# Low halves of the attention probabilities in one operation per head pair, with the late values stacked anew

## Chip, cores, metric

One Trainium2 chip, all 8 cores. Each core runs the same program on its own 4 of the 32 batch items, and nothing is exchanged between cores. The metric is the device time of the slowest core, in microseconds (us).

## What is computed

Two blocks, one after the other, on x of 32 x 64 x 512: cross-attention to a context of 128 tokens, self-attention, and a feed-forward part, each behind a layer norm and with a residual. The change touches the two cross-attentions (16 heads of 96, later 32 heads of 128, 4 key/value heads in both):

```python
hidden = jnp.concatenate([context, latents], axis=1)      # 128 + 64 = 192 keys
q, k, v = latents @ Wq, hidden @ Wk, hidden @ Wv
attn = softmax(einsum('bkgqd,bksd->bkgqs', q, k) * scale) # per item: heads x 64 x 192
out = einsum('bkgqs,bksd->bkgqd', attn, v) @ Wo
```

## The kernel before, in words

Every fp32 number that goes into a matrix product is held as two bf16 halves, a high half HI (the rounded value) and a low half LO (the rest), and a product is three passes: HI by HI, HI by LO, LO by HI. ScalarE writes HI, then VectorE writes LO as "value minus HI". Weights come by DMA into `stage` (fp32); a "split" makes their halves, HI by VectorE (L992) or ScalarE (L860) and LO mostly by GpSimd (L831).

A planner writes one list of jobs, and each engine walks this list in order, so what stands on an engine's queue is fixed. A job that fills one of the two projection banks is written by TensorE, then read by ScalarE (L861 to L865) and by VectorE (L1020 to L1027); TensorE may fill a bank again only when `proj_free` says that VectorE is done with the one two before.

Cross-attention runs in units: a unit U is one key/value head, one item, and four heads, that is two head pairs i. There are 16 units in the first cross-attention (X0) and 32 in the second (X1). A unit goes through these jobs, those of neighbouring units interleaved:

- `s` (TensorE): scores, 192 per row and pair; `sm` (VectorE, L1033): row maximum; `sx` (ScalarE, L871): exponentials into `probs` in fp32
- `n` (VectorE, L1037): reciprocal of the row sum; `ph` (ScalarE, L880): HI of the normalised probabilities
- `pl` (VectorE, L1042): their LO, in four operations, for each pair one of 128 columns (context keys) and one of 64 (late keys)
- `t` (TensorE, L1282): six 128x128 transposes of `halves`, which waits for `pl`; `te` (ScalarE, L886) copies them out to `pT`
- `p` (TensorE, L1293 to L1296): five matmuls, values by turned blocks; `pe` (ScalarE L890, VectorE L1049): halves of the result, for the output projection

`halves` holds three blocks of 128 per pair: block 0 is HI of the 128 context keys, block 1 is HI of the 64 late keys beside LO of the 64 late keys, block 2 is LO of the context keys. The value matmuls are HI values by block 0, HI values by block 2, LO values by block 0, late HI values (stored twice, in partitions 0 to 63 and 64 to 127) by block 1, and late LO values by the first 64 rows of block 1.

The values come from jobs `vc` (values of the context, one per item, 4 in each cross-attention) and `vl` (late values, one per two items). For `vc` ScalarE makes one operation over 128 partitions; for `vl` it makes four over 64 partitions (two items, two copies). In X0 `vc/0`, `vl/0`, `vc/1`, `vc/2`, `vl/1` and `vc/3` are spread over the first units. In X1 `vc/0` lies in the softmax of the first self-attention (tokens FIRST), `vc/1` at its end, `vc/2` behind the feed-forward part, and `vc/3` ahead of the first unit.

Of the kernel before, what the change touches and what calls it, by code (L numbers as in the profile page):

```python
# [19 lines left out]
ALU = mybir.AluOpType  # L20
# [4 lines left out]
P = 128  # L25
BATCH, L, D, S = 32, 64, 512, 128
GB = BATCH // CORES
# [4 lines left out]
KV = 4  # L32
KEYS = S + L
EPS = 1e-5
HI, LO = 0, 1
# [71 lines left out]
X0, X1 = Cross(0, 0, 16, 96), Cross(1, 3, 32, 128)  # L107
# [371 lines left out]
def build_program():  # L479
# [19 lines left out]
    with ExitStack() as ctx:  # L499
# [27 lines left out]
        halves = sb("halves", [P, 2, 6, P], BF16)  # L527
        maskb = sb("maskb", [P, L], BF16)
        small = sb("small", [P, 96])
        k1T = sb("k1T", [P, 2, KV, GB, KEYS], BF16)  # L530
        v1 = sb("v1", [P, 2, GB, KV * X1.hd], BF16)
        vl1 = sb("vl1", [P, 2, GB, KV * X1.hd], BF16)
# [21 lines left out]
        negmax, rowsum, rinv = [col(2) for _ in range(2)], [col(2) for _ in range(2)], [col(2) for _ in range(2)]  # L554
# [27 lines left out]
        cv = Carve()  # L582
        probs, pT = cv([2, 2, KEYS], F32), cv([2, 6, P])
# [4 lines left out]
        cv = Carve(after)  # L588
        att1 = cv([2, 2, 8, TOK])
        free = cv.at  # L590
        q1 = cv([2, 2, GB, 8, L])
        queries, atts = {X0: q0, X1: q1}, {X0: att0, X1: att1}
        keysT, values, late_values = {X0: k0T, X1: k1T}, {X0: v0, X1: v1}, {X0: vl0, X1: vl1}

# [2 lines left out]
        cv = Carve(after)  # L597
        sc, spT = cv([SLOTS, GROUPS // 2, L], F32), cv([2, 2, KC, 2, P])
        cv = Carve(free)
# [5 lines left out]

        cv = Carve(0, k1T[:, :].rearrange("p s v b k -> p (s v b k)"))
        hT, h32 = cv([2, 8, TOK]), cv([2, 512], F32)
        cv = Carve(0, vl1[:, :].rearrange("p s b d -> p (s b d)"))
        fT, eT = cv([2, 2, TOK]), cv([2, 2, TOK])
        cv = Carve(after)  # L610
        routed, y32, yc = cv([NT, D], F32), cv([NT, D], F32), cv([NT, D], F32)
# [2 lines left out]
        cv = Carve(0, k1T[:, :].rearrange("p s v b k -> p (s v b k)"))  # L614
        zn, zq, gl = (cv([NT, D], F32) for _ in range(3))
        cv = Carve(0, v1[:, :].rearrange("p s b d -> p (s b d)"))
# [30 lines left out]
        def fill_views(j, part):  # L647

            ps, c = proj[j.F % 2], j.c
            if j.kind == "kc":  # L650
                return unpacked(c, ps.rearrange("p (b t) -> p b t", b=GB), j.kv, lambda rows, kv: keysT[c][rows, part, kv, :, 0:S])
            if j.kind == "kl":
                return [view for i in range(pair_size(j))
                        for view in unpacked(c, ps[:, i * TOK:(i + 1) * TOK].rearrange("p (b t) -> p b t", b=GB), 2 * j.pair + i,
                                             lambda rows, kv: keysT[c][rows, part, kv, :, S:KEYS])]
            if j.kind == "vc":
                return [(ps[:, 0:KV * c.hd], values[c][:, part, j.b, :])]
            if j.kind == "vl":

                return [(ps[64 * b:64 * b + 64, 0:KV * c.hd], late_values[c][64 * i:64 * i + 64, part, 2 * j.t + b, :])  # L660
                        for i in range(2 if part == HI else 1) for b in range(2)]
            if j.kind == "q":
                return unpacked(c, ps[:, 0:TOK].rearrange("p (b t) -> p b t", b=GB), j.h, lambda rows, h: queries[c][rows, j.kv % 2, part, :, h, :])
            if j.kind == "xt":
                return [(ps.rearrange("p (k t) -> p k t", k=KC), xT[:, part, :, j.t * P:(j.t + 1) * P])]
            if j.kind == "ap":
                return [(ps[:, 0:KC * L].rearrange("p (k t) -> p k t", k=KC), satt[:, part, :, j.b * L:(j.b + 1) * L])]
            dst = fT if j.kind == "f" else eT
            return [(ps[:, 0:2 * P].rearrange("p (k t) -> p k t", k=2), dst[:, part, :, j.t * P:(j.t + 1) * P])]
# [36 lines left out]
        def split_probs(j, i):  # L706

            return halves[:, j.U % 2, 3 * i:3 * i + 3].rearrange("p n k -> p (n k)")[:, 0:KEYS]

        def low_probs(j, i, late):  # L710

            return halves[:, j.U % 2, 3 * i + 1, L:P] if late else halves[:, j.U % 2, 3 * i + 2, :]

        def turned_unit(j, block):

            return pT[:, j.U % 2].rearrange("p (i n) k -> p i n k", i=2)[:, :, block, :]
# [50 lines left out]
        whole = {}  # L767
# [23 lines left out]
        block = ctx.enter_context(nc.Block())  # L791
# [192 lines left out]
        def _(dve):  # L984
            for j in steps:
                k = j.kind
# [51 lines left out]
                elif k == "pl":  # L1038
                    dve.wait_ge(sm["p_hi"], j.U + 1)
                    for i in range(2):  # L1040
                        for late, keys in ((False, slice(0, S)), (True, slice(S, KEYS))):
                            ins = dve.scalar_tensor_tensor(out=low_probs(j, i, late), in0=probs[:, j.U % 2, i, keys], scalar=rinv[j.U % 2][:, i:i + 1],  # L1042
                                                           in1=split_probs(j, i)[:, keys], op0=ALU.mult, op1=ALU.subtract)
                    ins.then_inc(sm["p_ok"], 1)
                elif k == "pe":
                    dve.wait_ge(sm["pv_hi"], j.U + 1)
# [113 lines left out]
                elif k == "wclamp":  # L1160

                    w = staged(chunks["tern"])
# [39 lines left out]
        def _(pe):  # L1202
# [8 lines left out]
            for j in jobs:  # L1211
# [72 lines left out]
                elif k == "p":  # L1284
# [4 lines left out]
                    pe.wait_ge(sm["proj_free"], max(ready[c.stage, "vc", j.b], ready[c.stage, "vl", j.b // 2]))  # L1289
                    heads = slice(j.kv * hd, (j.kv + 1) * hd)  # L1290
                    out = pv[0:hd, at:at + 4 * L]
                    for n, (s, block) in enumerate(((HI, 0), (HI, 2), (LO, 0))):
                        pe.matmul(out, values[c][:, s, j.b, heads], turned_unit(j, block), start=n == 0, stop=False, skip_group_check=True)  # L1293

                    pe.matmul(out, late_values[c][:, HI, j.b, heads], turned_unit(j, 1), start=False, stop=False, skip_group_check=True)
                    mm = pe.matmul(out, late_values[c][0:L, LO, j.b, heads], turned_unit(j, 1)[0:L], start=False, stop=True, skip_group_check=True)  # L1296
# [232 lines left out]
```

## Time and profile before

| | |
|---|---|
| runs | 511.52, 514.41, 538.28 us; median 514.41 us |
| profiled execution | 512.31 us, of which the slowest core's span is 510.7 us |
| spans of the 8 cores | 505.8 to 510.7 us |
| TensorE | 399.0 us busy, 78% |
| VectorE | 329.6 us busy, 65%, 817 instructions |
| ScalarE | 272.8 us busy, 53%, 872 instructions |
| GpSimd | 200.5 us busy, 39% |

The stages of the span: X0 from about 42 to 140 us, self-attention and feed-forward to about 276 us, X1 to about 443 us, then the second self-attention and the last part. A busy share is a mean over these; which engine ends last must be read stage by stage. "Idle before" in the rows is the time for which an engine stood still ahead of an instruction, with the work that let it go on.

### The profile page before, as it was taken

To read this page: it belongs to the slowest core of one execution; us is meant where nothing else is said; L and a number is where in the kernel's file an instruction comes from. 1 tells how busy PE (TensorE), PEld (TensorE's weight loads), DVE (VectorE), ACT (ScalarE), POOL (GpSimd) and SP (SyncE) were. 2 spreads that over 40 slices of the span, in tenths; PEclk is the share of its full clock that TensorE was granted. 3 is DMA by queue.
4 is the path that set the end of the run, shared out by engine and by line. 5 is a ranking of instruction groups with operands and counts; after the bars stand their busy time and mean duration, and the time that the engine had idled before them with its cause. 6 is when DMAs were issued, how large, how long until landed. Compare 5 with 4: busy or idle time off the path is not lost.

```text
span 510.7 us, 11596 instructions; the slowest of 8 cores (505.8 to 510.7 us)
## 1 busy us (share of the span) xinstructions
PE 399.0 (78%) x3638; PEld 260.3 (51%) x3638; DVE 329.6 (65%) x817; ACT 272.8 (53%) x872; POOL 200.5 (39%) x191
## 2 busy tenths in 40 slices
PE   1777777977777846879879997899999988677673
PEld 1254545744366432566347575676775544455431
DVE  3464668667645764565768677697787575558645
ACT  2466957656036673132132687776776652469712
POOL 2244815355953231453436352364466160300011
PEclk9999978989979875899899999999999998796588
DMA  7482532224330022222204242045223220000001
GB/s 218 149 227 84 144 125 82 85 85 146 108 140 24 20 83 85 83 84 83 83 15 152 85 165 84 2 166 166 83 85 125 83 83 1 1 3 2 1 2 41
DMA packets 7707, 44.51 MB, mean 87 GB/s; under 512 B 992, under 2 KB 1120, under 8 KB 3424
## 3 DMA queue, kind: packets, MB, share of 16 engines
q1 hardware_dynamic: 7648, 43.77, 25.8%
q8 instruction: 31, 0.51, 0.4%
q14 instruction: 28, 0.23, 0.1%
HBM read 43.24 MB, written 0.52 MB: 86 GB/s over the span
## 4 chain that ended last, share of the span: by engine, by line
PE 47%; ACT 18%; DVE 17%; issue 12%; DMA 2%; POOL 2%; DVEq 1%; ACTq 0%; SPq 0%; POOLq 0%
PE banks L1206 37%; ACT area L940 5%; DVE halves L1042 3%; PE banks L1282 3%; ACT halves L880 3%; DVE ring L992 2%; DMA stage<-w_wk 2%; ACT area L864 2%; DVE area L1026 2%; PE banks L1293 2%; ACT area L871 1%; PE banks L1296 1%; PE banks L1369 1%; ACT ring L860 1%; ACT vx L932 1%
## 5 line engine op out<-in xcount | busy, mean ns | idle before, releaser
L831 POOL TENSOR_TENSOR ring<-stage,ring 128x512 bf16<-128x512 f32 (+4 forms) x152 | 170.7, 1137 | 227.6 <-DVE ring L992 207.2
L1206 PE MATMUL banks<-xT,ring 128*128 128x256 bf16 (+1 forms) x1116 | 103.2, 252 | 10.9 <-DVE xT L1026 3.5
L1206 PEld LDWEIGHTS banks<-xT,ring 128*128 128x128 bf16 x1116 | 87.9, 101 | 23.4 <-issue 16.6
L1206 PE MATMUL banks<-ring,area 128*128 128x512 bf16 (+1 forms) x336 | 90.0, 420 | 3.9 <-DVE area L1026 3.9
L1042 DVE SCALAR_TENSOR_TENSOR halves<-area,small,halves 128x128 bf16<-128x128 f32 x192 | 60.1, 373 | 35.5 <-ACT halves L880 35.1
L992 DVE CAST ring<-stage 128x512 bf16<-128x512 f32 (+4 forms) x132 | 62.9, 496 | 0.2
L1206 PEld LDWEIGHTS banks<-ring,area 128*128 128x128 bf16 (+1 forms) x336 | 34.8, 106 | 44.9 <-issue 19.2
L886 ACT ACTIVATE area<-banks 128x768 bf16<-128x768 bf16 x48 | 38.9, 810 | 29.8 <-PE banks L1282 29.2
L864 ACT ACTIVATE area<-banks 128x256 bf16<-128x256 f32 (+5 forms) x88 | 36.3, 412 | 29.0 <-PE banks L1206 21.9
L880 ACT ACTIVATE halves<-area,small 128x192 bf16<-128x192 f32 x96 | 38.0, 445 | 9.6 <-DVE small L1037 9.6
L871 ACT ACTIVATE area<-banks,small 128x192 f32<-128x192 f32 x96 | 38.9, 411 | 5.4 <-DVE small L1033 5.1
L940 ACT ACTIVATE area<-banks,small 128x64 f32<-128x64 f32 x128 | 38.4, 355 | 5.0 <-DVE small L1112 4.7
L1026 DVE TENSOR_TENSOR area<-banks,area 128x256 bf16<-128x256 f32 (+4 forms) x72 | 31.1, 433 | 13.4 <-ACT area L864 12.5
L1282 PE MATMUL banks<-consts_sb,halves 128*128 128x128 bf16 x288 | 25.1, 221 | 15.7 <-DVE halves L1042 15.7
L890 ACT ACTIVATE area<-banks 128x256 bf16<-128x256 f32 (+1 forms) x48 | 18.3, 382 | 31.0 <-PE banks L1296 30.4
L1049 DVE TENSOR_TENSOR area<-banks,area 128x256 bf16<-128x256 f32 (+1 forms) x48 | 20.1, 420 | 19.4 <-ACT area L890 18.8
L835 POOL TENSOR_TENSOR small<-small 128x1 f32<-128x1 f32 x12 | 7.3, 607 | 61.7 <-DVE small L1009 61.7
L940 ACT ACTIVATION_READ_ACCUMULATOR area<-banks,small 128x1 f32 x128 | 31.3, 249 | 0.0
L1033 DVE TENSOR_REDUCE small<-banks 128x2 f32<-128x384 f32 x48 | 26.2, 546 | 4.9 <-PE banks L1206 4.5
L1282 PEld LDWEIGHTS banks<-consts_sb,halves 128*128 128x128 bf16 x288 | 18.5, 96 | 20.2 <-issue 19.2
L1369 PE MATMUL banks<-consts_sb,area 128*128 128x128 f32 x64 | 14.5, 374 | 16.0 <-DVE area L1119 15.9
L1206 PE MATMUL banks<-k1T,area 128*128 128x192 bf16 x192 | 21.3, 247 | 2.5 <-DVE area L1026 2.4
(152 smaller groups left out, 583.9 us busy)
## 6 DMA issues: line engine op xcount, KB each, us to landing
stage<-w_wq SPq DMA_DIRECT2D x8, 1024.0 KB, 5.9
stage<-w_wo SPq DMA_DIRECT2D x8, 1024.0 KB, 5.9
stage<-w_wq SPq DMA_DIRECT2D x4, 768.0 KB, 7.1
stage<-w_wo SPq DMA_DIRECT2D x4, 768.0 KB, 6.3
stage<-w_a_wq SPq DMA_DIRECT2D x2, 1024.0 KB, 6.1
stage<-w_a_wo SPq DMA_DIRECT2D x2, 1024.0 KB, 5.9
stage<-w_up SPq DMA_DIRECT2D x2, 1024.0 KB, 6.6
stage<-w_down SPq DMA_DIRECT2D x2, 1024.0 KB, 5.9
```

Of the source, the lines that this page charges most:

```text
L831: pool.tensor_tensor(split(j.c, LO, j.cols), staged(j.c, j.cols), split(j.c, HI, j.cols), ALU.subtract).then_inc(sm["lo_pool"], 1)
L864: ins = act.activation(dst, src, ACT.Copy, scale=j.c.scale if k in ("kc", "kl") else 1.0)
L871: ins = act.activation(probs[:, j.U % 2, i, :], score[j.U % 2][:, i * KEYS:(i + 1) * KEYS], ACT.Exp, bias=negmax[j.U % 2][:, i:i + 1], acc ...
L880: ins = act.activation(split_probs(j, i), probs[:, j.U % 2, i, :], ACT.Copy, scale=rinv[j.U % 2][:, i:i + 1])
L886: act.activation(pT[:, j.U % 2].rearrange("p n k -> p (n k)"), turned16, ACT.Copy).then_inc(sm["t_free"], 1)
L940: ins = act.activation(sc[:, j.A % SLOTS, i], group_scores(j)[:, i], ACT.Exp, bias=smax[:, j.A % SLOTS, i:i + 1], accum_out=ssum[:, j.A % ...
L992: dve.tensor_copy(split(j.c, HI, j.cols), staged(j.c, j.cols)).then_inc(sm["hi_dve"], 1)
L1026: ins = dve.tensor_tensor(lo, src, hi, ALU.subtract)
L1033: dve.tensor_reduce(negmax[j.U % 2], score[j.U % 2][:, 0:2 * KEYS].rearrange("p (i k) -> p i k", i=2), AX.X, ALU.max, negate=True).then_in ...
L1042: ins = dve.scalar_tensor_tensor(out=low_probs(j, i, late), in0=probs[:, j.U % 2, i, keys], scalar=rinv[j.U % 2][:, i:i + 1], in1=split_pr ...
L1206: mm = pe.matmul(ps, stat(s), mov(m), start=first and n == 0, stop=last and n == 2, skip_group_check=True)
L1282: mm = pe.transpose(turned16[:, n * P:(n + 1) * P], halves[:, j.U % 2, n], identb)
```

## The change

The low halves of a pair become one operation of 192 columns. They are written as one run behind the 192 high ones, so the blocks are divided anew: block 0 as before; block 1 is HI of the 64 late keys beside LO of context keys 0 to 63; block 2 is LO of context keys 64 to 127 beside LO of the 64 late keys. The value matmuls stay five, with the same shapes: HI values by block 0, LO values by block 0, a new array `mixed` by block 2, and `late_values` by block 1 twice. For that, partitions 64 to 127 of `late_values` HI now hold the values of context keys 0 to 63, and `mixed` holds the values of context keys 64 to 127 above the late ones. ScalarE writes these: a `vc` job now takes three operations (one of 128 partitions, two of 64) in place of one; a `vl` job keeps four. `mixed` lies in `k1T` for X0 and in `area` for X1; `fT` and `eT` move to the other half of `vl1`. No wait is added or taken away.

```diff
+        v1x = cv([GB, KV * X1.hd])
+        v0x = Carve(0, k1T[:, :].rearrange("p s v b k -> p (s v b k)"))([GB, KV * X0.hd])
+        mixed = {X0: v0x, X1: v1x}
...
-        cv = Carve(0, vl1[:, :].rearrange("p s b d -> p (s b d)"))
+        cv = Carve(GB * KV * X1.hd, vl1[:, :].rearrange("p s b d -> p (s b d)"))
         fT, eT = cv([2, 2, TOK]), cv([2, 2, TOK])
...
             if j.kind == "vc":
-                return [(ps[:, 0:KV * c.hd], values[c][:, part, j.b, :])]
+                w = slice(0, KV * c.hd)
+                whole = (ps[:, w], values[c][:, part, j.b, :])
+                return [whole, (ps[0:L, w], late_values[c][L:P, HI, j.b, :]), (ps[L:P, w], mixed[c][0:L, j.b, :])] if part == HI else [whole]
             if j.kind == "vl":
-                return [(ps[64 * b:64 * b + 64, 0:KV * c.hd], late_values[c][64 * i:64 * i + 64, part, 2 * j.t + b, :])
-                        for i in range(2 if part == HI else 1) for b in range(2)]
+                w = slice(0, KV * c.hd)
+                late = [(ps[L * b:L * b + L, w], late_values[c][0:L, part, 2 * j.t + b, :]) for b in range(2)]
+                return late + [(ps[L * b:L * b + L, w], mixed[c][L:P, 2 * j.t + b, :]) for b in range(2)] if part == HI else late
...
-        def low_probs(j, i, late):
-            return halves[:, j.U % 2, 3 * i + 1, L:P] if late else halves[:, j.U % 2, 3 * i + 2, :]
+        def low_probs(j, i):
+            return halves[:, j.U % 2, 3 * i:3 * i + 3].rearrange("p n k -> p (n k)")[:, KEYS:2 * KEYS]
...
                     for i in range(2):
-                        for late, keys in ((False, slice(0, S)), (True, slice(S, KEYS))):
-                            ins = dve.scalar_tensor_tensor(out=low_probs(j, i, late), in0=probs[:, j.U % 2, i, keys], scalar=rinv[j.U % 2][:, i:i + 1],
-                                                           in1=split_probs(j, i)[:, keys], op0=ALU.mult, op1=ALU.subtract)
+                        ins = dve.scalar_tensor_tensor(out=low_probs(j, i), in0=probs[:, j.U % 2, i, :], scalar=rinv[j.U % 2][:, i:i + 1],
+                                                       in1=split_probs(j, i), op0=ALU.mult, op1=ALU.subtract)
...
-                    for n, (s, block) in enumerate(((HI, 0), (HI, 2), (LO, 0))):
-                        pe.matmul(out, values[c][:, s, j.b, heads], turned_unit(j, block), start=n == 0, stop=False, skip_group_check=True)
+                    for s in (HI, LO):
+                        pe.matmul(out, values[c][:, s, j.b, heads], turned_unit(j, 0), start=s == HI, stop=False, skip_group_check=True)
+                    pe.matmul(out, mixed[c][:, j.b, heads], turned_unit(j, 2), start=False, stop=False, skip_group_check=True)
```

## Rows read from the trace of the kernel before

**Rows 1.** The page: busy us (share of the span) and instructions; chain by engine.

```profile
PE 399.0 (78%) x3638; PEld 260.3 (51%) x3638; DVE 329.6 (65%) x817; ACT 272.8 (53%) x872; POOL 200.5 (39%) x191
...
PE 47%; ACT 18%; DVE 17%; issue 12%; DMA 2%; POOL 2%; DVEq 1%; ACTq 0%; SPq 0%; POOLq 0%
```

**Rows 2.** Busy time by stretch: us; PE, PEld, DVE, ACT, POOL; clock, DMA, GB/s.

```profile
42.00:140.00 98.00, 77.44 (x539) 49.62 (x536) 63.82 (x181) 61.23 (x170) 55.23 (x49) 0.93 0.32 108
...
330.00:420.00 90.00, 87.25 (x679) 57.37 (x676) 69.04 (x199) 59.32 (x178) 45.65 (x40) 1.00 0.32 109
```

**Rows 3.** Waits in 42 to 140 us: total us, times, longest.

```profile
PE banks L1282 <- DVE halves L1042: 12.5, 9, 3.9
```

**Rows 4.** Waits in 276 to 420 us.

```profile
PE banks L1282 <- DVE halves L1042: 1.9, 7, 0.4
```

**Rows 5.** Groups of instructions by form, whole span: busy us, mean ns.

```profile
L1042 DVE SCALAR_TENSOR_TENSOR halves<-area,small,halves 128x128 bf16<-128x128 f32 x96 | 41.5, 432 | 35.5 <-ACT halves L880 35.1
...
L1042 DVE SCALAR_TENSOR_TENSOR halves<-area,small,halves 128x64 bf16<-128x64 f32 x96 | 30.1, 314 | 0.0
```

**Rows 6.** Line L1042: least, median and greatest duration in ns.

```profile
L1042 DVE SCALAR_TENSOR_TENSOR halves<-area,small,halves x192: 270/339/1255, 49.7 to 423.6; 128x128 bf16<-128x128 f32 x96, 128x64 bf16<-128x64 f32 x96
```

**Rows 7.** Timeline, an undisturbed `pl` job: start, us, instruction.

```profile
303.16 1.01 DVE L1042 SCALAR_TENSOR_TENSOR halves<-area,small,halves 128x128 bf16<-128x128 f32 x4 [0.84 <-ACT halves L880]
```

**Rows 8.** Timeline, the longest `pl` job, beside GpSimd's splits.

```profile
54.84 10.30 POOL L831 TENSOR_TENSOR ring<-stage,ring 96x512 bf16<-96x512 f32 x10 [1.36 <-DVE ring L992]
...
62.46 3.02 DVE L1042 SCALAR_TENSOR_TENSOR halves<-area,small,halves 128x128 bf16<-128x128 f32 x4 [2.85 <-ACT halves L880]
...
65.74 0.53 PE L1282 MATMUL banks<-consts_sb,halves 128*128 128x128 bf16 x6 [3.90 <-DVE halves L1042]
```

**Rows 9.** Groups by form in 42 to 140 us: ScalarE's copies over 64 partitions.

```profile
L864 ACT ACTIVATE area<-banks 64x384 bf16<-64x384 f32 x8 | 3.9, 483 | 1.1 <-PE banks L1206 1.0
```

**Rows 10.** Groups by form in 276 to 420 us: the same over 512 columns.

```profile
L864 ACT ACTIVATE vl<-banks 64x512 bf16<-64x512 f32 x4 | 2.4, 591 | 0.3 <-PE banks L1206 0.2
```

**Rows 11.** Timeline, behind `vc/0`, then `vc/1`, `vc/2` and `vc/3` of X0.

```profile
45.40 1.97 ACT L864 ACTIVATE area<-banks 64x384 bf16<-64x384 f32 x4 [1.05 <-PE banks L1206]
...
50.40 1.04 ACT L864 ACTIVATE area<-banks 128x384 bf16<-128x384 f32 x2
...
51.28 1.01 DVE L1026 TENSOR_TENSOR area<-banks,area 128x384 bf16<-128x384 f32 x2
...
52.46 0.80 ACT L880 ACTIVATE halves<-area,small 128x192 bf16<-128x192 f32 x2 [0.19 <-DVE small L1037]
...
72.35 0.49 ACT L864 ACTIVATE area<-banks 128x384 bf16<-128x384 f32 x1 [2.14 <-PE banks L1206]
...
73.96 0.81 ACT L886 ACTIVATE area<-banks 128x768 bf16<-128x768 bf16 x1
```

**Rows 12.** Timeline, the four `vc` jobs of X1 and what follows each.

```profile
183.61 0.64 ACT L864 ACTIVATE v<-banks 128x512 bf16<-128x512 f32 x1
...
205.83 0.60 ACT L864 ACTIVATE v<-banks 128x512 bf16<-128x512 f32 x1 [1.94 <-PE banks L1206]
...
207.58 0.55 PE L1380 MATMUL banks<-area,vx 128*32 128x64 bf16 x48 [1.37 <-DVE v L1026]
...
261.70 0.60 ACT L864 ACTIVATE v<-banks 128x512 bf16<-128x512 f32 x1 [2.23 <-PE banks L1206]
...
263.83 5.40 PE L1206 MATMUL banks<-xT,wk 128*128 128x256 bf16 x48 [1.64 <-DVE xT L1026]
...
284.33 0.60 ACT L864 ACTIVATE v<-banks 128x512 bf16<-128x512 f32 x1 [0.65 <-PE banks L1206]
...
285.94 0.80 ACT L880 ACTIVATE halves<-area,small 128x192 bf16<-128x192 f32 x2 [1.01 <-DVE small L1037]
```

**Rows 13.** Critical chain, in order of time, in 180 to 210 us.

```profile
184.26 2.37 ACT area L940 x16
```

**Rows 14.** Busy time by stretch, the slow-clock stretch behind the wait of rows 8.

```profile
66.00:74.00 8.00, 6.97 (x39) 4.21 (x37) 3.70 (x12) 3.43 (x10) 0.00 (x0) 0.57 0.34 135
```

## Prediction

> **What bounds the kernel now.** I read the page first. TensorE is busy 78% of the span, VectorE 65%, ScalarE 53%, and the chain of work that ended last lies on TensorE for 47%, on ScalarE for 18% and on VectorE for 17% [rows 1]. So no engine bounds it everywhere, and a change on VectorE or ScalarE must be judged where the chain passes through them. The busy time by stretch says where. In X1 from 330 to 420 us TensorE works 87.25 of 90 us [rows 2]: most of what VectorE saves there is saved beside a full TensorE and brings nothing. In X0 TensorE works 77.44 of 98 us, with VectorE at 63.82 and ScalarE at 61.23 [rows 2]. There the units are a ring of short steps from engine to engine, and a step cut short shortens the ring. The waits show how often `pl` is such a step: in X0 the transposes stand still for it 9 times, 12.5 us in total [rows 3]; in X1 up to 420 us 7 times, 1.9 us in total [rows 4]. The timelines then show single places: the cheapest and the dearest `pl` job [rows 7, 8], and what stands behind each `vc` job [rows 11, 12].
>
> **What the change removes: 96 VectorE operations.** 192 operations of `pl` become 96, which were busy 41.5 + 30.1 = 71.6 us [rows 5]. An operation of 192 columns is not in the trace. The least duration, of 64 columns, is 270 ns, and the median over both forms, which I take for an undisturbed one of 128 columns, is 339 ns [rows 6]: 69 ns for 64 columns more, so some 408 ns for 192. Four operations last 1.01 us from first start to last end [rows 7], while their durations add up to 2 x 339 + 2 x 270 = 1218 ns, so each of three followers overlaps the one before by 70 ns. Two of 192 columns then take 2 x 408 - 70 = 746 ns: 0.26 us saved per unit. From below it is bounded by nothing saved (the work per column stays), from above by half of 1.01, 0.5 us (if only the number of operations counted). I take 0.26, since the two forms measured give the slope.
>
> Where does it count? In X0 at the 9 waits. One of them is of another kind: at 62.46 us four operations take 3.02 us while GpSimd runs ten splits without a pause from 54.84 us, each about 1.03 us, and TensorE idles 3.90 us for it [rows 8]. The operations get in one by one between the splits, 3.02 / 4 = 0.76 us each. Two would take 1.51 by that share and somewhat more for their width: I take 1.77, so 1.25 us saved here, between 0.26 (if width alone counts) and 1.51. The Trainium skill ("SBUF — State Buffer", section "SBUF: two separate sides") says that a VectorE operation with two SBUF inputs and a GpSimd operation that reads SBUF exclude each other, the second waiting for the first to end. By that rule two operations meet at most two splits where four met three or more, and the saving is the 1.25 above; if the engines only shared a bandwidth it would be 0.26. The trace agrees with the rule as far as 3.02 against 1.01 us goes.
>
> X0 gives 8 x 0.26 + 1.25 = 3.3 us. X1 gives no more at a wait than the wait is long: 7 waits of 1.9 / 7 = 0.27 us, 7 x 0.24 = 1.7 us. Everything else is hidden behind TensorE [rows 2]. Gain: 5.0 us; with the bounds 3.5 to 8. GpSimd is held up less too, but it stands before VectorE's casts, not the other way round, so I give that nothing.
>
> **What it adds: 16 ScalarE copies.** Each of 8 `vc` jobs gets two more copies over 64 partitions, ahead of the signal for which VectorE's LO waits. One costs 483 ns at 384 columns [rows 9] and 591 ns at 512 [rows 10]. So 0.97 us for a job of X0, 1.18 for one of X1, 4 x 0.97 + 4 x 1.18 = 8.6 us in all. Behind the waiting LO stand, on VectorE, the reciprocal and with it `ph`, and TensorE's next fill but one.
>
> - X0 `vc/0`: ScalarE idles 1.05 us behind it, before the four copies of `vl/0` [rows 11]. Nothing; 0.97 if that rest were gone.
> - X0 `vc/1` and `vc/2` come together at 50.40 us and end at 51.44; VectorE's two LO run to 52.29, and `ph` waits for the reciprocal behind them at 52.46 with 0.19 us to spare [rows 11]. With 1.94 us more the second LO starts at about 53.4 in place of 51.8: 1.6 us on the path, as ScalarE has hardly a gap up to 65 us.
> - X0 `vc/3` at 72.35 us ends at 72.84, and the next job of weight is `te` at 73.96 [rows 11]: over a microsecond of rest, partly filled by `pe`. I take 0.35, between 0 and 0.97.
> - X1 `vc/0` at 183.61 us stands in the chain, straight ahead of sixteen exponentials [rows 12, 13]: 1.18.
> - X1 `vc/1`: TensorE waits 1.37 us at 207.58 for its LO [rows 12]: 1.18.
> - X1 `vc/2`: ScalarE goes on at once to the halves of xT, for whose LO TensorE waits 1.64 us at 263.83 [rows 12]: 1.18.
> - X1 `vc/3`: `ph` at 285.94 waits 1.01 us for a reciprocal behind this LO [rows 12], and the first transposes wait for that unit: 1.18.
>
> Cost: 1.6 + 0.35 + 4.7 = 6.7 us, between 3.4 (half hidden, as other work slides into the gaps) and 8.6.
>
> **What costs nothing.** Five value matmuls of unchanged shapes per unit replace five; `vl` has four copies as before; the new places in memory bring no wait. Six transposes as before.
>
> **Sum.** 6.7 - 5.0 = +1.7 us on a span of 510.7: 512.4 us. The profiled execution took 512.31, so 1.6 us lie around its span: 514.0. It was 2.1 us below the median of the runs, 514.41, and 0.8 above their least. I put the new time at 514.5 us: no change that can be told. What tells a change of this kernel from none is about 2%, 10 us.
>
> **Rivals.**
> - *The copies hide, the saving stays.* For it: ScalarE is the least busy of the three [rows 1], and ahead of three of the four `vc` jobs of X1 it idles 0.65 to 2.23 us [rows 12]. Against it: it idles there because it waits for the very bank that `vc` fills, and the followers wait in turn. With half the cost, 3.4 - 5.0 = -1.6: span 509.1, time about 511. Chance 0.22.
> - *The clock falls behind the copies (the slower side).* TensorE's granted clock was 0.57 from 66 to 74 us, between the levels of 1.2 and 2.4 GHz, after the engine had idled 3.90 us; at 6.97 us busy this cost about 0.43 x 6.97 = 3.0 us [rows 8, 14]. Each `vc` job of X1 makes a standstill 1.2 us longer. If the clock falls behind three of them, the change costs 1.7 + 9 = 10.7 us, time 523 to 525; below three it does not decide. Against it: the waits of 1.37 and 1.64 us become 2.6 to 2.8, still short of 3.9. Chance 0.05. The Trainium skill ("TensorE: Matmul & The Clock Gate", Part 1) has the gate follow how busy the engine has been, with two levels only, which is why a longer standstill can tip a whole stretch.
> - *The clock recovers in X0.* The idle ahead of 66 us gets 1.25 us shorter, so the 3.0 us may come back: about 511. Chance 0.10, as a wait of 2.6 us stays and ScalarE's copies ahead of it thin out TensorE's work.
> - *The merge saves nothing.* If an operation of 192 columns takes as long as the two that it replaces, the copies remain: 512.3 + 6.7 = 519. Against it: a fixed part is plain in 270 ns for 64 and 339 for 128 columns [rows 6]. Chance 0.08.
>
> The forecast itself, a balance within 3 us, gets 0.55.
>
> **How the numbers follow.** The lower end of the range takes costs of 3.4, gains of 5.0 and the recovered clock: 512.3 - 4.6, about 508, less a microsecond for the spread between runs: 507. The upper end takes all copies on the path, 8.6, gains of 3.5 and one fall of the clock, 3.0: 512.3 + 8.1, about 520.5, and the same spread: 521.5. Below or above that lie less than 2 in 10. Slower by over 2% needs the fallen clock, 0.05, or a mishap of that size: 0.06. Faster by over 2% would need more than all gains and the clock together: 0.02. Within: 0.92.
>
> **What would show it.** The group of L1042: 96 operations of 128x192, undisturbed ones near 408 ns, busy below 50 us in place of 71.6; two per `pl` job in 0.75 us. VectorE with 721 instructions, ScalarE with 888, 8.6 us more in its L864 copies. The transposes' waits for `pl` down from 12.5 us in X0 by about 3, and from 1.9 in X1 to nearly nothing. The four places of X1 each 1.2 us later than before, against the `vc` fill. It would be wrong if the stretch from 140 to 276 us did not grow by about 3.5 us, if X1 from 330 to 420 us changed by more than one, or if the clock of X0 moved from 0.93.

## The result and the profile after

The changed kernel takes 515.89 us (median of 12 runs, 513.77 to 516.79), the kernel before 514.22 us on the same chip. The ratio is 1.004, 95% interval 1.002 to 1.0059: about 2 us slower, far within the 2% that counts as a change. A second series gave 1.0054 (1.0034 to 1.0073). Ratios leave out the runs in which one die (cores 0 to 3 or 4 to 7) had a lower clock and took over 1% longer than the other, or which took over 1.5% more than the kernel's fastest.

The page of the changed kernel, slowest core: its span, busy times, chain by engine, and the group of low halves.

```profile
span 513.4 us, 11491 instructions; the slowest of 8 cores (511.2 to 513.4 us)
...
PE 398.2 (78%) x3613; PEld 262.6 (51%) x3638; DVE 319.0 (62%) x721; ACT 282.0 (55%) x888; POOL 199.6 (39%) x191
...
PE 48%; ACT 22%; DVE 13%; issue 12%; DMA 2%; POOL 2%; DVEq 1%; ACTq 0%; SPq 0%; POOLq 0%
...
L1047 DVE SCALAR_TENSOR_TENSOR halves<-area,small,halves 128x192 bf16<-128x192 f32 x96 | 45.5, 515 | 34.0 <-ACT halves L886 33.9
```

Beside [rows 1]: VectorE has the 96 instructions less and ScalarE the 16 more; the group of low halves went from 71.6 us [rows 5] to 45.5. The chain tells the trade: VectorE's share fell from 17% to 13%, ScalarE's rose from 18% to 22%. (Line numbers have moved: L1042 is L1047, L1282 is L1287, L864 is L870, L880 is L886, L1026 is L1032.)

The waits of the transposes for the low halves, first in 42 to 140 us, then in 276 to 420 us, beside [rows 3] and [rows 4]:

```profile
PE banks L1287 <- DVE halves L1047: 10.1, 9, 2.5
...
PE banks L1287 <- DVE halves L1047: 1.3, 1, 1.3
```

Nine waits remain in X0 and are 2.4 us shorter in total; of the seven in X1 one is left. And the stretch that the prediction took as bound by TensorE, beside [rows 2]:

```profile
330.00:420.00 90.00, 87.17 (x699) 59.98 (x707) 65.44 (x167) 62.60 (x189) 44.48 (x39) 1.00 0.28 101
```

VectorE works 65.44 us in place of 69.04, TensorE 87.17 in place of 87.25. That looks as if the saving bought nothing here, but a busy share says nothing of how much work passes in a stretch. The transposes of the 12th and of the 30th unit of X1 do, before (core 1) and changed (core 2):

```profile
335.38 0.52 PE L1282 MATMUL banks<-consts_sb,halves 128*128 128x128 bf16 x6
...
413.23 0.52 PE L1282 MATMUL banks<-consts_sb,halves 128*128 128x128 bf16 x6
```

```profile
343.06 0.52 PE L1287 MATMUL banks<-consts_sb,halves 128*128 128x128 bf16 x6
...
419.04 0.52 PE L1287 MATMUL banks<-consts_sb,halves 128*128 128x128 bf16 x6
```

These 18 units take 77.85 us before and 75.98 changed: 1.9 us are saved in the very stretch where the prediction allowed for one at most. It is the same on every core of every kernel here: 77.8 to 77.9 us with four operations per unit in X1, 75.8 to 76.0 with two. The eleven intervals ahead of them take 47.1 us in both kernels: the three among them that end with a wait of [rows 4] became 0.25 us shorter each, but another grew from 4.23 to 5.02.

Where the time went can be read by stage. The table is worked out, to about 0.1 us, from first and last starts of single lines in the traces: for each of the eight cores the us between two marks, and of these the median. The marks are the first and last transposes of X0, the last value projection of the first self-attention (L1102 in the kernel before), the last sum of the feed-forward part (L1139), the first and last transposes of X1, and the end of the span. The other kernels are those of the experiments below.

| us between marks | before | changed | low halves merged, no copies | copies, not merged | only X0 changed | only X1 changed | VectorE copies in its gaps |
|---|---|---|---|---|---|---|---|
| units of X0 | 74.5 | 76.3 | 74.4 | 77.3 | 76.5 | 74.3 | 73.3 |
| to the last value projection | 50.7 | 50.8 | 51.0 | 50.6 | 50.7 | 50.8 | 50.8 |
| to the last sum (`vc/0`, `vc/1` of X1 lie here) | 73.5 | 75.5 | 72.9 | 75.2 | 73.6 | 75.2 | 70.7 |
| to the first transposes of X1 (`vc/2`, `vc/3`) | 36.4 | 38.5 | 37.6 | 41.8 | 37.9 | 41.5 | 38.7 |
| units of X1 | 136.1 | 133.8 | 133.9 | 136.3 | 136.4 | 133.9 | 133.6 |
| to the end | 86.4 | 85.1 | 85.4 | 86.2 | 86.1 | 84.5 | 85.4 |

The row of X1's units is the saving there, 2.2 us or more in each kernel that merges in X1 and in none that does not; 0.7 to 1.9 us more come behind it in the same kernels, for which no run shows the cause. The rows above show the price, but not cleanly: up to the first transposes of X1 the two kernels without new copies in X1 take 37.6 and 37.9 us where the kernel before takes 36.4. TensorE's granted clock in this stage was 0.97 in the kernel before (core 1) and 0.93 in the merge alone (core 3), so a part of such a difference can be the clock.

The medians of X0 hide two groups of cores, with a different clock. Before, core 2 and core 1 (busy us of PE, PEld, DVE, ACT, POOL; clock, DMA, GB/s):

```profile
82.00:92.00 10.00, 8.43 (x64) 5.60 (x64) 7.26 (x24) 7.07 (x22) 4.62 (x4) 1.00 0.38 124
```

```profile
82.00:92.00 10.00, 8.10 (x48) 4.69 (x45) 6.62 (x22) 5.67 (x17) 6.15 (x6) 0.83 0.28 105
```

Six cores have the full clock here and take 74.0 to 74.6 us for the units of X0; two have 0.83, take 77.0 and 77.2, and are the two longest of the kernel. Of the merge alone five of eight cores are in the slower group, of the changed kernel three. Like compared with like, the medians of X0 are 74.4 us before, 73.1 with the merge alone, 76.2 changed and 77.3 with the copies alone at the full clock, and 77.1, 74.7 and 78.3 for the first three in the slower group. So the merge does save 1.3 to 2.4 us in X0, where 74.5 and 74.4 in the table show nothing. Why the clock falls on one core and not on its neighbour was not shown.

### The profile page after: what moved, and what is told of

Read it like the earlier page. It is cut to its first block, busy times and chain, and to the rows that moved or that the text cites. A ratio compares the mean times of both kernels' runs of the same rounds, so it can differ in the third digit from the quotient of the medians.

```text
span 513.4 us, 11491 instructions; the slowest of 8 cores (511.2 to 513.4 us)
## 1 busy us (share of the span) xinstructions
PE 398.2 (78%) x3613; PEld 262.6 (51%) x3638; DVE 319.0 (62%) x721; ACT 282.0 (55%) x888; POOL 199.6 (39%) x191
## 4 chain that ended last, share of the span: by engine, by line
PE 48%; ACT 22%; DVE 13%; issue 12%; DMA 2%; POOL 2%; DVEq 1%; ACTq 0%; SPq 0%; POOLq 0%
PE banks L1211 38%; ACT area L946 7%; ACT area L870 3%; PE banks L1287 3%; DMA stage<-w_wk 2%; ACT halves L886 2%; DVE ring L998 2%; DVE area L1032 2%; PE banks L1298 1%; PE banks L1302 1%; ACT area L877 1%; DVE halves L1047 1%; ACT ring L866 1%; ACT area L892 1%; ACT vx L938 1%
## 5 line engine op out<-in xcount | busy, mean ns | idle before, releaser
L1211 PE MATMUL banks<-xT,ring 128*128 128x256 bf16 (+1 forms) x1116 | 105.7, 255 | 11.4 <-DVE xT L1032 3.2
L1211 PE MATMUL banks<-ring,area 128*128 128x512 bf16 (+1 forms) x322 | 82.8, 406 | 4.9 <-DVE area L1032 3.8
L998 DVE CAST ring<-stage 128x512 bf16<-128x512 f32 (+4 forms) x132 | 67.2, 528 | 0.2
L1047 DVE SCALAR_TENSOR_TENSOR halves<-area,small,halves 128x192 bf16<-128x192 f32 x96 | 45.5, 515 | 34.0 <-ACT halves L886 33.9
L870 ACT ACTIVATE area<-banks 128x256 bf16<-128x256 f32 (+5 forms) x96 | 41.0, 427 | 29.0 <-PE banks L1211 22.5
L1211 PEld LDWEIGHTS banks<-ring,area 128*128 128x128 bf16 (+1 forms) x336 | 33.7, 103 | 42.0 <-issue 14.7
L1032 DVE TENSOR_TENSOR area<-banks,area 128x256 bf16<-128x256 f32 (+4 forms) x72 | 31.3, 434 | 21.8 <-ACT k1T L870 13.1
L886 ACT ACTIVATE halves<-area,small 128x192 bf16<-128x192 f32 x96 | 38.0, 445 | 10.6 <-DVE small L1043 10.4
L946 ACT ACTIVATE area<-banks,small 128x64 f32<-128x64 f32 x128 | 38.5, 352 | 5.4 <-DVE small L1117 2.8
L1287 PE MATMUL banks<-consts_sb,halves 128*128 128x128 bf16 x288 | 25.4, 223 | 12.5 <-DVE halves L1047 12.5
L1287 PEld LDWEIGHTS banks<-consts_sb,halves 128*128 128x128 bf16 x288 | 19.0, 97 | 16.0 <-issue 14.9
```

The costliest lines, as they stand in the source:

```text
L870: ins = act.activation(dst, src, ACT.Copy, scale=j.c.scale if k in ("kc", "kl") else 1.0)
L886: ins = act.activation(split_probs(j, i), probs[:, j.U % 2, i, :], ACT.Copy, scale=rinv[j.U % 2][:, i:i + 1])
L946: ins = act.activation(sc[:, j.A % SLOTS, i], group_scores(j)[:, i], ACT.Exp, bias=smax[:, j.A % SLOTS, i:i + 1], accum_out=ssum[:, j.A % ...
L998: dve.tensor_copy(split(j.c, HI, j.cols), staged(j.c, j.cols)).then_inc(sm["hi_dve"], 1)
L1032: ins = dve.tensor_tensor(lo, src, hi, ALU.subtract)
L1047: ins = dve.scalar_tensor_tensor(out=low_probs(j, i), in0=probs[:, j.U % 2, i, :], scalar=rinv[j.U % 2][:, i:i + 1], in1=split_probs(j, i) ...
```

## Experiments

**The merge alone.** The kernel before, with the low halves as one operation per pair; blocks and values no longer match, and nothing is stacked.

```diff
-                        for late, keys in ((False, slice(0, S)), (True, slice(S, KEYS))):
-                            ins = dve.scalar_tensor_tensor(out=low_probs(j, i, late), in0=probs[:, j.U % 2, i, keys], ...
+                        ins = dve.scalar_tensor_tensor(out=low_probs(j, i), in0=probs[:, j.U % 2, i, :], ...
```

> The kernel before with one edit: the low halves of a pair are one operation of 192 columns, written behind the high ones. Nothing is stacked anew and the value matmuls stay as they were, so what this leaves out is the matching of values to blocks (the attention result is not the reference's); the work of every other engine is unchanged. Theory A (the prediction's account: saving and copies are two separate terms): the saving alone, 5.0 us less than before, or 4.1 if the pl job beside GpSimd's burst gains 0.35 us in place of the 1.25 predicted, ratio 0.990 to 0.992. Theory B (the merge saves nothing on the path, only VectorE's busy time): ratio 0.998 to 1.002. Both expect the group of low halves at 96 operations, 0.75 us for an undisturbed pair.

Measured: 0.9915 (0.9895 to 0.9936), 4.4 us less. The saving reaches the end of the kernel; theory B falls. It is not made of the parts the prediction gave. Two views of X0 show that, beside the 18 units of X1 above. In the middle of X0 ScalarE starts `ph` (L880) once in 4.2 us per unit. One such round without the merge, core 1 of the kernel before:

```profile
78.88 0.80 ACT L880 ACTIVATE halves<-area,small 128x192 bf16<-128x192 f32 x2 [0.58 <-DVE small L1037]
...
79.78 1.00 DVE L1042 SCALAR_TENSOR_TENSOR halves<-area,small,halves 128x128 bf16<-128x128 f32 x4 [0.60 <-ACT halves L880]
...
81.23 0.86 DVE L1026 TENSOR_TENSOR area<-banks,area 96x256 bf16<-96x256 f32 x2
...
83.10 0.80 ACT L880 ACTIVATE halves<-area,small 128x192 bf16<-128x192 f32 x2 [0.58 <-DVE small L1037]
```

And the same round with it, timeline of core 3 of this kernel (start, us, instruction, idle before):

```profile
76.98 0.80 ACT L880 ACTIVATE halves<-area,small 128x192 bf16<-128x192 f32 x2 [0.84 <-DVE small L1037]
...
77.89 0.75 DVE L1041 SCALAR_TENSOR_TENSOR halves<-area,small,halves 128x192 bf16<-128x192 f32 x2 [0.60 <-ACT halves L880]
...
78.48 0.76 ACT L864 ACTIVATE area<-banks 96x256 bf16<-96x256 f32 x2
...
78.89 0.52 PE L1281 MATMUL banks<-consts_sb,halves 128*128 128x128 bf16 x6 [1.20 <-DVE halves L1041]
...
79.35 0.86 DVE L1026 TENSOR_TENSOR area<-banks,area 96x256 bf16<-96x256 f32 x2 [0.38 <-ACT area L864]
...
81.22 0.80 ACT L880 ACTIVATE halves<-area,small 128x192 bf16<-128x192 f32 x2 [0.85 <-DVE small L1037]
```

`pl` lasts 0.75 us and not 1.00, just as worked out (746 ns). But the round is 81.22 - 76.98 = 4.24 us, against 83.10 - 78.88 = 4.22 before. VectorE, ready sooner, now idles 0.38 us for the query copies of ScalarE (L864); from `ph` to its next L1026 it is 79.35 - 76.98 = 2.37 us here and 81.23 - 78.88 = 2.35 there. By these rows the ring in these units runs through ScalarE's and VectorE's queues, and the transposes, although they wait 1.2 us for `pl`, hang beside it. Later waits of X0 do give something: the last six intervals between transposes, with five of the nine waits, take 27.04 us on core 1 before (from 100.49 us) and 26.09 on core 3 with the merge. The other view is the job beside GpSimd's train of splits:

```profile
61.95 1.64 DVE L1041 SCALAR_TENSOR_TENSOR halves<-area,small,halves 128x192 bf16<-128x192 f32 x2 [2.85 <-ACT halves L880]
```

1.64 us where [rows 8] have 3.02: 1.38 saved, where the prediction took 1.25.

**The copies alone.** The changed kernel with four operations again, written to the new places.

```diff
-                        ins = dve.scalar_tensor_tensor(out=low_probs(j, i), in0=probs[:, j.U % 2, i, :], ...
+                        for keys in (slice(0, S), slice(S, KEYS)):
+                            ins = dve.scalar_tensor_tensor(out=low_probs(j, i)[:, keys], in0=probs[:, j.U % 2, i, keys], ...
```

> The changed kernel with one edit undone: the low halves are again four operations per unit (128 and 64 columns), written to the new places; the copies by ScalarE stay. So it is the kernel before plus the 16 copies. Theory A (each copy delays the chain where the prediction put it): 6.7 us more than before, ratio 1.013, bounds 1.007 to 1.017. Rival (the copies hide in ScalarE's gaps and something else slows the changed kernel, such as the clock): no more than 2 us more, ratio up to 1.004.

Measured: 1.0149 (1.013 to 1.0169), 7.6 us more; 6.7 was worked out. The rival, that the copies hide, falls. Together with the first run the two terms make +3.2 us; the two series of the changed kernel found +2.1 and +2.8.

**One stage at a time.** A set NEW names the cross-attentions with the new layout; the other keeps its old lines.

```diff
-... if part == HI else [whole]
+... if part == HI and c in NEW else [whole]
```

> Only the first cross-attention has the new layout (one operation of 192 columns, stacked values, 8 copies of 384 columns); the second is as before. Theory A with the burst term corrected: saving 8 x 0.26 + 0.35 = 2.4 us, copies 1.95 us: 0.5 us less than before, ratio 0.999. With the prediction's burst term of 1.25 us: 1.35 us less, 0.997. Rival (ScalarE is full from 50 to 65 us, so all four jobs' copies count, 3.9 us): 1.5 us more, 1.003.

> Only the second cross-attention has the new layout, the first is as before. Theory A: copies 4.7 us, saving 1.7: 3.0 us more than before, ratio 1.006. Rival (TensorE-bound stage swallows the copies too): 1.7 us less, 0.997. If the changed kernel is the sum of its parts, the ratios of this run and of the one with only the first stage multiply to 1.004.

Measured: X0 alone 1.0036 (1.0019 to 1.0053), X1 alone 1.0052 (1.0035 to 1.0068). X1 is as expected, 3.0 us more against 2.7 measured. X0 costs 1.9 us where both forms of theory A had it gain; its number is that of the rival, but the traces have another cause beside the rival's full ScalarE. The time is that of the slowest core, and in the trace of X0 alone the four cores whose clock fell from 82 to 92 us (0.78 to 0.87) are the four longest, 513.3 to 515.0 us; the other four take 510.2 to 511.3. Two places of X0 say more. The copies behind `vc/1` and `vc/2` cost what was worked out; timeline of the changed kernel, core 2:

```profile
50.90 0.80 ACT L886 ACTIVATE halves<-area,small 128x192 bf16<-128x192 f32 x2 [0.43 <-DVE small L1043]
...
54.11 0.56 DVE L1032 TENSOR_TENSOR area<-banks,area 128x384 bf16<-128x384 f32 x1 [0.89 <-ACT k1T L870]
...
55.62 0.56 DVE L1032 TENSOR_TENSOR area<-banks,area 128x384 bf16<-128x384 f32 x1 [0.95 <-ACT k1T L870]
...
56.35 0.80 ACT L886 ACTIVATE halves<-area,small 128x192 bf16<-128x192 f32 x2
```

VectorE stands still twice for a copy of ScalarE (k1T holds the stacked values here), and from `ph` to `ph` it is 5.45 us, against 52.46 [rows 11] - 48.77 = 3.69 in the kernel before, whose first start is this row: 1.76 more, 1.6 forecast.

```profile
48.77 0.80 ACT L880 ACTIVATE halves<-area,small 128x192 bf16<-128x192 f32 x2 [0.43 <-DVE small L1037]
```

And the job beside GpSimd's train did not get its 1.25 us, in the changed kernel, core 2:

```profile
58.47 9.13 POOL L837 TENSOR_TENSOR ring<-stage,ring 96x512 bf16<-96x512 f32 x9 [3.12 <-DVE ring L998]
...
66.36 2.69 DVE L1047 SCALAR_TENSOR_TENSOR halves<-area,small,halves 128x192 bf16<-128x192 f32 x2 [2.85 <-ACT halves L886]
```

2.69 us, not 1.64, for the same two operations. The durations of the single ones tell them apart; first the merge alone (core 3), then the changed kernel (core 2), least, median, greatest of the two:

```profile
L1041 DVE SCALAR_TENSOR_TENSOR halves<-area,small,halves x2: 418/862/1307, 61.9 to 62.3; 128x192 bf16<-128x192 f32 x2
```

```profile
L1047 DVE SCALAR_TENSOR_TENSOR halves<-area,small,halves x2: 1301/1380/1460, 66.4 to 67.7; 128x192 bf16<-128x192 f32 x2
```

In the one trace the first operation got in at once, 418 ns being the undisturbed duration, and only the second stood behind a split of GpSimd; in the other both did. With four operations in X0 the job lasted 3.01 to 3.03 us on each of 24 cores (the kernel before, the copies alone, X1 alone). With two it lasted 1.64 us on five of eight cores of the merge alone and of X0 alone, but on one of eight of the changed kernel and on three of eight when that was run again; on the others 2.67 to 2.69. These are not the only values: where VectorE's copies stand ahead of the job (the last kernel below) it lasted 2.14 to 2.18 us on 14 of 16 cores. So what the merge saves here depends on when the job arrives, between 0.33 and 1.38 us in the kernels without such copies. The job bears on the clock as well: of the five cores of X0 alone with 1.64 us four had a slow-clock stretch behind it half as long as on the cores with 2.69 (clock from 64 to 78 us 0.88 on core 2, 0.76 on core 3), and three of them took 74.5 to 74.6 us for X0's units against 78.0 to 78.3.

The stage splits leave a third thing. Their ratios multiply to 1.0088, more than the changed kernel's 1.004 or 1.0054. One difference that the traces show is the clock behind `vc/2` of X1. The busy time by stretch (us; PE, PEld, DVE, ACT, POOL; granted clock), first the kernel before, then X1 alone on core 2:

```profile
256.00:262.00 6.00, 4.12 (x21) 1.76 (x19) 4.56 (x9) 2.66 (x5) 1.87 (x3) 1.00 0.01 3
262.00:268.00 6.00, 4.36 (x41) 3.75 (x40) 2.48 (x6) 1.54 (x4) 2.31 (x2) 1.00 0.12 25
```

```profile
256.00:262.00 6.00, 4.54 (x15) 1.94 (x16) 3.27 (x8) 1.58 (x4) 1.70 (x2) 0.72 0.01 3
262.00:268.00 6.00, 2.97 (x17) 1.97 (x15) 1.98 (x4) 2.38 (x4) 2.31 (x2) 0.72 0.03 4
```

and, in the timeline of X1 alone, TensorE's wait behind the copies:

```profile
265.36 1.01 PE L1223 MATMUL banks<-xT,wk 128*128 128x256 bf16 x4 [3.03 <-DVE xT L1039]
```

The wait of 1.64 us [rows 12] has become 3.03, and the clock is at 0.72 in both stretches, between its two levels of 1.2 and 2.4 GHz, where it was full. From the last sum to the first transposes this kernel takes 41.5 us, 5.1 more than before and 3.6 to 3.9 more than the two kernels without copies in X1, of which two jobs' copies are 2.4; the changed kernel takes 37.6 to 40.6, some cores with the slow stretch and some without. So the rival with the clock does occur, at one of its places and not three, and it depends on the moment as well as on the copies: the merge alone, which adds none, has 36.8 to 37.8 here, and the changed kernel, with the same copies, 37.6 on four of its cores. That the unmatched sum of the two halves of the change comes from this alone was not shown.

**The signal ahead of the copies.** ScalarE signals after the whole copy, then makes the two small ones from the values in SBUF; the value matmul waits on a semaphore of their own.

```diff
                     ins.then_inc(sm["proj_hi"], 1)
+                    if k == "vc":
+                        act.wait_ge(sm["proj_hi"], j.H + 1)
+                        for src, dst in stacked(j):
+                            ins = act.activation(dst, src, ACT.Copy)
+                        ins.then_inc(sm["mix_ok"], 1)
```

> The changed kernel, but ScalarE signals after the whole copy of a vc job, so VectorE's LO and TensorE's next fill no longer wait for the two small copies; these follow on ScalarE at once and read the values from SBUF in place of the bank, and the value matmul with the stacked values waits for them on a semaphore of its own. Theory A (the copies cost mostly because the signal, and with it the bank, is held up): where ScalarE idled afterwards (vc/1, and in part vc/2, vc/3 of the second cross-attention) the cost goes; at vc/1 and vc/2 of the first and vc/0 of the second ScalarE's own queue is on the chain and it stays. Some 2.5 to 3.5 us less than the changed kernel, ratio to before 0.997 to 0.999. Rival B (the cost is ScalarE's time in its queue, whatever the signal): as the changed kernel, 1.003 to 1.005.

Measured: 1.0014 (0.9986 to 1.0042). The middle lies 1.3 to 2.1 us under the changed kernel's 1.004 and 1.0054, but the interval takes in the kernel before at its one end and 1.004 at the other: not settled.

**VectorE copies, at once.** The same two copies stand on VectorE, directly behind the low half of the value job; the value matmul waits on the same new semaphore.

```diff
+                    if k == "vc":
+                        for src, dst in stacked(j):
+                            ins = dve.tensor_copy(dst, src)
+                        ins.then_inc(sm["mix_ok"], 1)
```

> The changed kernel, but the two small copies of a vc job are made by VectorE from the values in SBUF, directly behind its LO and the signal that frees the bank; ScalarE makes only the whole copy. Theory A (it is ScalarE's copies alone that cost): bf16 copies of VectorE inside SBUF should take well under the 415 ns of its copies from fp32, so 16 of them some 3 to 5 us of VectorE's time of which a part is hidden; ratio to before 0.993 to 0.996. Rival B (VectorE is as tight as ScalarE at these places): 0.998 or more.

Measured: 1.0002 (0.9982 to 1.0023). The middle lies below the changed kernel's, though the intervals touch (1.002 to 1.0059), and it is not better than the kernel before. Theory A asked for 0.993 to 0.996, so this speaks for the rival: VectorE is as tight as ScalarE at these places.

**VectorE copies, where it waits anyway.** The same copies, moved ahead of VectorE's wait for the high halves of the first unit that needs them.

```diff
                 elif k == "pl":
+                    if j.kv == 0 and j.half == 0 and not (j.c is X0 and j.b == 3):
+                        for src, dst in stacked(j):
+                            ins = dve.tensor_copy(dst, src)
+                        ins.then_inc(sm["mix_ok"], 1)
                     dve.wait_ge(sm["p_hi"], j.U + 1)
```

> As the kernel with VectorE's copies, but each item's two copies stand on VectorE ahead of the low halves of the first unit that needs them, where VectorE waits for ScalarE's high halves anyway (0.4 to 1.1 us in the trace of before); only those of the fourth item of the first cross-attention stay directly behind their LO. Theory A (the merge is worth what it gave alone, 0.9915, when the copies are hidden): ratio to before 0.991 to 0.993, better than both kernels. Rival B (the copies only move): 0.995 to 0.998.

Measured: 1.0048 (1.0026 to 1.0071). This number can't be read without the cores behind it: in each of its runs one or two neighbouring pairs of cores were granted a clock of 0.85 to 0.88 and took 509 to 517 us, while the others, at 0.90 to 0.92, took 501 to 506; in one run four more cores, at 0.77 to 0.78, took 533 to 535. In the traced run the clock of such a core stood at 0.81 over long stretches, where core 4 had 0.97. Core 2:

```profile
210.00:240.00 30.00, 25.25 (x373) 21.21 (x358) 16.57 (x33) 8.06 (x17) 14.95 (x15) 0.81 0.25 87
```

The time is that of the slowest core, so it is set by these pairs. The cores at 0.89 and above do speak for the mechanism: their median is 504.2 us, against 508.6 in the kernel before on the same chip. So the same kernel was run once more on another chip, beside the changed kernel and the one before:

> The same kernel as dve_gap once more, on another chip or at another hour: in its runs two neighbouring cores of one die had a granted clock of 0.86 while the others ran about 504 us at 0.91. Theory A (the merge is worth its 4 us when VectorE copies in its gaps, and the two slow cores were the chip's): ratio to before 0.991 to 0.994. Rival B (the denser kernel brings the lower clock on two cores wherever it runs): again 1.003 or more, with a pair of cores near 0.865.

> The changed kernel itself, beside the one before and beside the kernel with VectorE's copies in the gaps, on the same chip. Both theories: ratio to before 1.002 to 1.006, as measured; it is here so that the two ways of copying are compared directly, 5 to 6 us apart by theory A.

Measured on one chip: 0.9884 (0.9859 to 0.991) for VectorE's copies in the gaps, 1.0054 for the changed kernel. Medians 507.31, 512.63 (before) and 516.01 us. No pair of cores fell behind: none took over 505.9 us in any run. Rival B falls; the gain has theory A's direction and is more than the 0.991 to 0.994 that it gave. This version beats both kernels, by 1.2% and 1.7%. One place of its timeline (core 0), ahead of the first unit of X1:

```profile
285.38 0.29 DVE L1057 COPY vl<-v 64x512 bf16<-64x512 bf16 x1
285.68 0.29 DVE L1057 COPY area<-v 64x512 bf16<-64x512 bf16 x1
286.00 0.75 DVE L1061 SCALAR_TENSOR_TENSOR halves<-area,small,halves 128x192 bf16<-128x192 f32 x2
```

An undisturbed copy takes VectorE 0.29 us, half of ScalarE's 0.59 [rows 10], and the pair fills time in which VectorE stood still for `ph` (0.61 us at this unit in the kernel before, by the row below). 0.9884 and 0.9915 (the merge alone) have intervals that overlap, so that copies in the gaps should be better than none is not shown. The traces have one thing that can make up such a difference: all eight cores here kept the full clock from 82 to 92 us, three of eight in the merge alone, and the table has 73.3 against 74.4 us for X0 and 70.7 against 72.9 up to the last sum.

```profile
286.85 1.14 DVE L1042 SCALAR_TENSOR_TENSOR halves<-area,small,halves 128x128 bf16<-128x128 f32 x4 [0.61 <-ACT halves L880]
```

## Why the prediction came out right, and where it did not

The median was put at 514.5 us with a range of 507 to 521.5; it was 515.89, and the forecast "+1.7 us, no change that can be told" met +2.1 (by the medians 515.89 - 514.22 = 1.7). The total came out as the difference of two right mechanisms, a saving and a price, which the first two experiments measured alone. Where within X0 and X1 the saving arises was forecast wrong, once too much and once too little, and that the total fits so closely is partly luck: the two terms measured alone, each off the same way, make +3.2.

- **An operation of 192 columns.** 408 ns and 0.75 us per unit were worked out from the two forms in the trace; measured 418 ns and 0.75 us. Right. The rival "the merge saves nothing" falls.
- **"X0 gives 8 x 0.26", a step that failed.** It counted each wait of the transposes as a place where the ring is cut short, 2.1 us. In the middle of X0 units keep their 4.2 us although `pl` is 0.25 us shorter: the wait is real, but the ring passes through ScalarE's query copies. The last six intervals, with five of the waits, gave 1 us. X0 gave 1.3 to 2.4 us in all, at like clock, where 3.3 was forecast. A wait says that an engine stood still for something, not that the end does.
- **"Everything else is hidden behind TensorE", the other step that failed.** X1 gave 2.2 us where 1.7 was taken, but not where it was taken. Up to 335 us what the waits gave was lost again at another interval. The 18 units from 335 to 413 us, in the stretch where TensorE works 87.25 of 90 us, became 1.9 us shorter, and the prediction named a change of more than one there as a sign that it was wrong. The three intervals with a wait for `pl` gave 1.0 of it; the other 0.9 lies at four intervals without one (4.38 to 4.21, 4.42 to 4.21, 4.31 to 4.21 and 5.42 to 5.01 us), and which step became shorter there stays open. So a share of 97% does not mean that nothing can be saved beside it.
- **The job beside GpSimd's train, mis-sized.** Predicted 1.25 us; 1.38 when the first operation finds a gap, 0.33 when it does not, and in the changed kernel it mostly did not. The Trainium skill ("SBUF — State Buffer", section "SBUF: two separate sides") has the engines exclude each other for whole instructions, whichever starts first. The two durations of 418 and 1460 ns agree with that. The prediction's step from it, that half as many operations meet so many splits fewer, did not hold: what counts is the moment of arrival.
- **The whole saving.** 5.0 us predicted, 4.4 measured (0.9915).
- **The copies.** 6.7 us predicted, 7.6 measured (1.0149). X0 in all: 77.3 - 74.4 = 2.9 us at the full clock against 1.95, of which `vc/1` and `vc/2` are 1.76 against 1.6. X1 `vc/0` and `vc/1`: 2.0 us in the changed kernel's stage against 2.4. X1 `vc/2` and `vc/3`: 2.1 against 2.4 less 0.3, and 5.1 to 5.4 where the clock fell, all three counted from the 36.4 us of the kernel before and so 1.2 to 1.5 less from the kernels without copies in X1.
- **"The copies hide"** (0.22) falls, by the run with the copies alone. **"The clock falls behind the copies"** (0.05 for three places) happened behind `vc/2`, on some cores. **"The clock recovers in X0"** (0.10) did not show in the mean, 0.91 to 0.94 after and 0.91 to 0.93 before. It did happen on four cores of X0 alone, each with the job beside GpSimd's train at 1.64 us, but on none of the eight cores of the changed kernel's first trace.
- **Two levels of the clock.** The prediction reasoned with 1.2 and 2.4 GHz alone. On core 2 of the kernel with VectorE's copies in the gaps the clock was 0.81 in each third of the 30 us from 210 us on, which is neither.

## What to carry to other kernels

A layout that saves one engine work has to be paid for by another, and the price is set by where the new instructions stand, not by how long they last: the same 16 copies cost 7.6 us ahead of ScalarE's signal, and nothing that could be measured in gaps of VectorE. Before a saving is multiplied by a number of waits, look in the timeline whether the next instruction of the shortened engine starts earlier too, or only waits for someone else. Read what a stretch gained from how far the same two instructions lie apart, not from busy shares: beside an engine at 97% something could still be saved. And as the slowest core is the time, compare cores that had the same clock before a stage is called unchanged. Beside a train of operations that excludes an engine, give its operations a range and not a mean.

## What the runs showed of the hardware

- Two VectorE operations of 128x192 beside GpSimd's back-to-back splits lasted 1.64, 2.15 or 2.69 us together on most cores, by the moment of arrival, where 0.75 is undisturbed; four lasted 3.01 to 3.03 us on each of 24 cores.
- A bf16 copy of 64x512 inside SBUF, to other partitions, takes VectorE 0.29 us undisturbed. Beside the splits two copies of 64x384 took 0.53 and 0.87 us (core 0, at 61.8 us, of the last kernel), where 0.26 is the least.
- On one chip pairs of neighbouring cores were held at a mean clock of 0.85 to 0.89, with 0.81 over whole stretches, and took about 10 to 20 us longer than the others of the same program: in each of the 12 runs of the kernel with VectorE's copies in its gaps, in 5 of 12 of the one that signals ahead of the copies, in 1 of 14 of the one where VectorE copies at once, and in 3 of 29 of the kernel before. The first of these kernels had no such pair in 6 runs on another chip. Why was not settled.
